# Second attention of a four-layer kernel: four heads at a time on strips of the TensorE array, with plain f32 keys and queries

## What was changed

Keys and queries stay plain f32: `ks`, its shuffles and the f32r split of the queries are gone, and the rotated keys are written once into `keys1`. Four heads are handled together. `s1` is split in two halves of two key tiles, with a head's 32 features on row strip j and both halves of the features accumulated; four strips write four PSUM banks. `su` sums the probabilities with ones on four column strips of 32, `o1` makes the values on four column strips, by halves of 32 features. The host lays out Wq and Wo accordingly. The diff, cut to its core:

```diff
-        for n in range(UNITS // 2):
-            for e in range(2):
-                order.append(("s1", 2 * n + e))
...
+            if n == B * E - 2:
+                order.append(("q1", 0))
+        for n in range(GROUPS):
+            order.append(("s1", n, 0))
+            if n < 3:
+                order.append(("ln1", 1, n))
+            if n:
+                order.append(("su", n - 1))
+            if n + 1 < GROUPS:
+                order.append(("q1", n + 1))
+            order.append(("s1", n, 1))
+            if n:
+                order.append(("o1", n - 1))
+            if n == 2:
+                order.append(("l1t", 1))
+            if n == G + 1:
+                order.append(("w1o", 0))
+        order += [("su", GROUPS - 1), ("w1p",), ("o1", GROUPS - 1), ("w1o", 1)]
...
@@ sync: 64 DMAs less
-            for i in range(G // 2):
-                sp.wait_ge(kl_sb, 2 * i + 2)
...
-                            sp.dma_start(stacked_half(0, 2 * i, j, part, half),
-                                         rot[HALF * j:HALF * (j + 1), 2 * i:2 * i + 2, half, 1 - part, :]
...
+            sp.dma_start(wo1, a["wo1"]).then_inc(in_wo, 16)
@@ GpSimd
-                        dst = src[:, 0, :] if n < G else rk1[:, n - G, half, :]
-                        nc.gpsimd.tensor_tensor(dst, src[:, 0, :], src[:, 1, :], op).then_inc(rkey_sb, 1)
-                elif kind == "s1":
-                    u = item[1]
-                    pool.wait_ge(clipped, u + 1)
...
-                    link(nc.gpsimd.tensor_tensor(half_sums, p4[:, 0:2, :], p4[:, 2:4, :], ALU.add))
...
-                    nc.gpsimd.tensor_tensor(sums[:, u % 4, :], half_sums[:, 0, :], half_sums[:, 1, :],
-                                            ALU.add).then_inc(summed, 1)
+                        nc.gpsimd.tensor_tensor(keys1[:, n // G, n % G, half, :], src[:, 0, :], src[:, 1, :],
+                                                op).then_inc(keys1_sb, 1)
@@ ScalarE, s1
+                    act.wait_ge(s1_ps, 2 * n + half + 1)
...
+                    for pair in range(2):
+                        nc.scalar.activation(pair_probs(n, half, pair), st2[pair][:, :].rearrange("p (h n) -> p h n", h=2),
+                                             ACT.Exp, scale=DK1 ** -0.5).then_inc(exp1, 1)
@@ VectorE
-                elif kind == "ks":
...
-                    nc.vector.tensor_tensor(rest, rest, rounded, ALU.subtract).then_inc(kl_sb, 1)
-                elif kind == "q1":
...
-                    nc.vector.tensor_tensor(qq[n % 2][:, 1, :], bank[6], qq[n % 2][:, 0, :].bitcast(f32),
-                                            ALU.subtract).then_inc(ql_sb, 1)
+                elif kind == "su":
+                    n = item[1]
+                    dve.wait_ge(sum_ps, n + 1)
+                    nc.vector.reciprocal(rs1[:, n % 2, :], bank[6][:, 0:S]).then_inc(rs1_sb, 1)
@@ TensorE
-                    for k in range(KT):
-                        for part in range(2):
-                            last = mm(st2[u % 2][:, k * S:(k + 1) * S], stacked(b, h)[:, k * P:(k + 1) * P],
-                                      qq[u // 2 % 2][:, part, (h % 2) * S:(h % 2 + 1) * S], start=(part == 0), stop=(part == 1))
+                    for part in range(2):
+                        last = mm(bank[7][:, part * S:(part + 1) * S], wq1[:, (2 * g + part) * P:(2 * g + part + 1) * P],
+                                  yT[:, b * S:(b + 1) * S])
...
+                elif kind == "s1":
...
+                        pe.wait_ge(exp1, 4 * n + 2 * half)
+                    for k in (2 * half, 2 * half + 1):
+                        for part in range(2):
+                            for j in range(4):
+                                r = 32 * j
+                                last = mm(bank[j][:, k % 2 * S:(k % 2 + 1) * S],
+                                          keys1[r:r + 32, b, g, part, k * P:(k + 1) * P], qq[n % 2][r:r + 32, part, :],
+                                          start=(part == 0), stop=(part == 1))
+                elif kind == "su":
...
+                    for k in range(KT):
+                        for j in range(4):
+                            last = mm(bank[6][32 * j:32 * j + 32, 0:S], ones[:, 0:32],
+                                      prob[:, 4 * (n % 2) + j, k * S:(k + 1) * S], start=(k == 0), stop=(k == KT - 1))
+                elif kind == "o1":
...
+                    for part in range(2):
+                        for k in range(KT):
+                            for j in range(4):
+                                w = (4 * g + j) * DK1 + part * HALF
+                                last = mm(bank[4 + n % 2][32 * j:32 * j + 32, part * S:(part + 1) * S],
+                                          v1[:, b * KT + k, w:w + HALF], prob[:, 4 * (n % 2) + j, k * S:(k + 1) * S],
+                                          start=(k == 0), stop=(k == KT - 1))
```

More of the change, by code:

```diff
@@ L45 @@
 RING = 8
-RING1 = 6
+GROUPS = B * G
+WHOLE = PAIRS - 2
 EARLY = 4
@@ L104, in build @@
         hT = reg_z[:, 2048:4096].rearrange("p (r f t) -> p r f t", r=2, f=FT)
-        oT1 = reg_z[:, :].rearrange("p (b a t) -> p b a t", b=B, a=PAIRS)
+        oT1 = reg_z[:, :].rearrange("p (b g w t) -> p b g w t", b=B, g=G, w=2)
         w1_at = next_at()
@@ L110, in build @@
         wv1 = reg_p[:, 7168:8192]
-        kst1 = [over(f"kst1_{i}", [P, H // 2, S2], f32r, at) for i, at in enumerate((w1_at, w2_at))]
         v1 = sb("v1", [P, CT, H * DK1])
@@ L125, in build @@
         wk1 = sb("wk1", [P, 2 * G, P])
-        sums = ctxT[:, :].rearrange("p (r q) -> p r q", r=4)
-        half_sums = v0[:, :, :, :].rearrange("p c h d -> p (c h d)")[:, 0:2 * S].rearrange("p (k q) -> p k q", k=2)
         reg_r_at = next_at()
@@ L130, in build @@
         cosT, sinT = reg_r[:, 0:S2], reg_r[:, S2:2 * S2]
-        qq = [over(f"qq{i}", [P, 2, 2 * S], f32r, at) for i, at in enumerate((wk1_at, reg_r_at))]
+        qq = [over(f"qq{i}", [P, 2, S], f32, at) for i, at in enumerate((wk1_at, reg_r_at))]
         maskb = sb("maskb", [P, C], u8)
@@ L211, in build @@
         h_ps, h_sb, y_ps, y_acc = sem("h_ps"), sem("h_sb"), sem("y_ps"), sem("y_acc")
-        rot_m, rkey_sb = sem("rot_m"), sem("rkey_sb")
-        kh_sb, kl_sb = sem("kh_sb"), sem("kl_sb")
-        kst_out = [[sem(f"kst{b}_out{i}") for i in range(2)] for b in range(B)]
+        rot_m, keys1_sb = sem("rot_m"), sem("keys1_sb")
         xbias, x_new = sem("xbias"), sem("x_new")
-        q1_ps, qh_sb, ql_sb = sem("q1_ps"), sem("qh_sb"), sem("ql_sb")
-        pv1, o1_sb = sem("pv1"), sem("o1_sb")
+        q1_ps, q1_sb = sem("q1_ps"), sem("q1_sb")
+        s1_ps, exp1, clipped = sem("s1_ps"), sem("exp1"), sem("clipped")
+        sum_ps, rs1_sb, o1_ps, o1_sb = sem("sum_ps"), sem("rs1_sb"), sem("o1_ps"), sem("o1_sb")
         sc_ps, sc_sb = sem("sc_ps"), sem("sc_sb")
@@ L265, in build @@
         left = list(tail[1])
-        kp_at = {1: 0, 2: 1, 4: 2, 6: 3, 9: 4, 10: 5, 11: 6, 12: 7}
+        kp_at = {1: 0, 2: 1, 4: 2, 6: 3, 8: 4, 10: 5, 12: 6, 13: 7}
         for n in range(B * E):
@@ L274, in build @@
             order.append(("yy", n))
-            if kp_at.get(n - 1, G) < G:
-                order.append(("ks", kp_at[n - 1]))
             if n < E:
@@ L310, in build, with pair_probs @@
                 norm[item] = 2 + len(norm)
[L312 to L327, removed]
+        def pair_probs(n, half, pair):
+            first = 4 * (n % 2) + 2 * pair
+            return prob[:, first:first + 2, half * 2 * S:(half + 1) * 2 * S]
         @block.sync
@@ L376, in _ @@
             sp.wait_ge(st_ps, UNITS)
-            for i in range(G // 2):
-                sp.wait_ge(kl_sb, 2 * i + 2)
-                for half in range(2):
-                    for part in range(2):
-                        for j in range(4):
-                            sp.dma_start(stacked_half(0, 2 * i, j, part, half),
-                                         rot[HALF * j:HALF * (j + 1), 2 * i:2 * i + 2, half, 1 - part, :]
[L384 to L395, removed]
+            sp.dma_start(wo1, a["wo1"]).then_inc(in_wo, 16)
             sp.wait_ge(fin, 1)
@@ L612, in _ @@
                     if n >= 2:
-                        act.wait_ge(st_ps, UNITS + 2 * n - 2)
-                    nc.scalar.activation(qq[n % 2][:, 0, :], bank[6], ACT.Copy).then_inc(qh_sb, 1)
+                        act.wait_ge(s1_ps, 2 * n - 2)
+                    nc.scalar.activation(qq[n % 2][:, :, :], bank[7].rearrange("p (w q) -> p w q", w=2),
+                                         ACT.Copy).then_inc(q1_sb, 1)
                 elif kind == "s1":
[L616 to L624, removed]
+                    _, n, half = item
+                    act.wait_ge(s1_ps, 2 * n + half + 1)
+                    if n >= 2:
+                        act.wait_ge(o1_ps, n - 1)
+                    elif n == 0:
+                        act.wait_ge(keys1_sb, 2 * GROUPS)
+                    for pair in range(2):
```

(137 more changed lines are left out.)

35 lines of the change are left out of this document (1 added, 34 removed).

## What the kernel has to compute

```python
lat = layer_norm(latents); ctx = layer_norm(context)
q = (lat @ Wq) -> heads;  k, v = split(ctx @ Wkv) -> heads
k = [k1 * cos - k2 * sin, k2 * cos + k1 * sin]          # k1, k2: halves of 32
attn = softmax(clip(q @ k.T * 64 ** -0.5, -11, 11))
out = (attn @ v) -> tokens @ Wo + bo
x = x + out
```

## Where the time went without the edit

| what | us |
|---|---|
| median of 3 runs (lowest, highest) | 297.33 (296.23, 317.6) |
| span of the profiled execution | 294.3 |
| TensorE matmul busy | 251.7 (86%) |
| VectorE busy | 203.5 (69%) |
| ScalarE busy | 130.7 (44%) |
| GpSimd busy | 121.0 (41%) |
| chain that ended last: TensorE, GpSimd, VectorE | 36%, 29%, 13% |

### Its profile

The page is one execution under the profiler, slowest core; times in us unless marked ns, Lnnn a source line. Parts: engine busy times, 40 slices in busy tenths (PEclk is TensorE's granted clock), DMA queues, the critical chain, the costliest instruction groups (busy, mean ns, idle before and its releaser), DMA issues.

```text
span 294.3 us, 4750 instructions
## 1 busy us (share of the span) xinstructions
PE 251.7 (86%) x1772; PEld 168.1 (57%) x1772; DVE 203.5 (69%) x393; ACT 130.7 (44%) x196; POOL 121.0 (41%) x129
## 2 busy tenths in 40 slices
PE   0532999999999899989999999967999999999841
PEld 0232333433345487867888798645677778767530
DVE  0761199988853325776769443899999986899673
ACT  0226344766679554335544342835455361635000
POOL 2319000000000002503324530697899996799710
PEclk9995799999999999999999999999999999999995
DMA  6956563287222000047056000056770000000001
GB/s 142 227 151 124 133 141 103 79 291 210 91 56 72 2 2 0 0 102 181 7 129 158 0 2 0 1 129 160 161 198 2 0 3 0 0 2 0 3 0 36
DMA packets 16059, 22.79 MB, mean 77 GB/s; under 512 B 2700, under 2 KB 8708, under 8 KB 15748
## 3 DMA queue, kind: packets, MB, share of 16 engines
q1 hardware_dynamic: 11790, 16.15, 23.2%
q10 hardware_dynamic: 4246, 6.34, 7.6%
HBM read 12.45 MB, written 1.45 MB: 47 GB/s over the span
## 4 chain that ended last, share of the span: by engine, by line
PE 36%; POOL 29%; DVE 13%; issue 8%; DMA 5%; ACTq 4%; ACT 3%; POOLq 1%; SPq 0%; DVEq 0%
PE b L879 22%; POOL v L497 15%; PE st L879 12%; POOL ctxT L500 10%; DVE nmax L704 6%; DMA reg_q<-q_scr 4%; ACTq L513 3%; POOL reg_p L489 2%; DMA q_scr<-reg_z 1%; POOL rstd L427 1%; ACT reg_p L608 1%; PE b L976 1%; ACT reg_p L576 1%; DVE reg_p L816 1%; DVE y L652 1%
## 5 line engine op out<-in xcount | busy, mean ns | idle before, releaser
L704 DVE TENSOR_REDUCE nmax<-b 128x1 f32<-128x512 f32 x64 | 41.3, 685 | 17.0 <-PE b L879 16.9
L497 POOL TENSOR_TENSOR v<-reg_p 128x512 f32<-128x512 f32 x32 | 45.1, 1410 | 18.8 <-DVE reg_p L841 15.2
L879 PE MATMUL b<-reg_p,v 128*9 128x256 f32 (+1 forms) x512 | 49.0, 380 | 1.1 <-ACT reg_z L582 1.1
L623 ACT ACTIVATE reg_p<-st 128x1024 f32<-128x1024 f32 x32 | 31.6, 1024 | 37.6 <-PE st L879 34.8
L594 ACT ACTIVATE reg_z<-st,b 128x256 f32<-128x256 f32 x64 | 27.8, 474 | 30.3 <-PE st L879 30.3
L576 ACT ACTIVATE reg_p<-st 128x1024 f32<-128x1024 f32 x32 | 31.9, 1022 | 9.5 <-PE st L879 6.7
L879 PE MATMUL st<-qq,kst 128*128 128x256 f32 x256 | 34.8, 289 | 0.0
L879 PEld LDWEIGHTS st<-qq,kst 128*128 128x128 f32 x256 | 31.6, 190 | 5.4 <-issue 4.6
L879 PEld LDWEIGHTS b<-w,reg_z 128*128 128x128 f32 x256 | 30.9, 192 | 4.6 <-issue 3.8
L879 PEld LDWEIGHTS b<-reg_p,v 128*9 128x9 f32 (+1 forms) x512 | 22.7, 113 | 18.2 <-issue 5.4
L841 DVE TENSOR_SCALAR reg_p<-reg_p 128x1024 f32<-128x1024 f32 x32 | 31.8, 1027 | 1.2 <-ACT reg_p L623 1.1
(11 more groups left out here) (155 smaller groups left out, 315.8 us busy)
## 6 DMA issues: line engine op xcount, KB each, us to landing
kst<-reg_p SPq DMA_DIRECT2D x48, 128.0 KB, 2.3
reg_k<-k_scr SPq DMA_DIRECT2D x6, 384.0 KB
w<-in_w ACTq DMA_DIRECT2D x1, 2048.0 KB, 9.1
kst<-reg_q SPq DMA_DIRECT2D x16, 128.0 KB, 2.3
reg_q<-q_scr SPq DMA_DIRECT2D x6, 192.0 KB
k_scr<-reg_z SPq DMA_DIRECT2D x6, 128.0 KB
ctxT<-in_ctxT SPq DMA_DIRECT2D x2, 256.0 KB, 9.1
reg_p<-in_wv ACTq DMA_DIRECT2D x1, 512.0 KB, 11.2
```

The source lines that it names most:

```text
L497: link(nc.gpsimd.tensor_tensor(half_sums, p4[:, 0:2, :], p4[:, 2:4, :], ALU.add))
L623: nc.scalar.activation(prob[:, u % RING1, :], st2[u % 2][:, :], ACT.Exp, scale=DK1 ** -0.5).then_inc(st_exp, 1)
L704: nc.vector.tensor_reduce(nmax[:, q, i:i + 1], bank[4 + mx % 2], AX.X, ALU.max, negate=True).then_inc(mx_done, 1)
L879: return nc.tensor.matmul(o, l, r, start=start, stop=stop)
```

## Measured

Faster: a run takes 2.8% less time than it did.

| | before | after |
|---|---|---|
| median, us | 296.99 | 288.62 |
| lowest, highest | 296.23, 317.6 | 287.72, 289.4 |
| span of the profiled execution | 294.3 | 286.9 |
| TensorE matmul busy | 251.7 | 250.9 |
| VectorE busy | 203.5 | 155.5 |

The ratio of after to before is 0.9715, with a 95% interval of 0.9667 to 0.9762: 2.8% faster, 8.4 us by the medians of the table. The 317.6 us was an execution in the chip's slower state, and without it the medians are 296.64 and 288.62, 8.0 us apart. TensorE works just as long as before; what fell is the work of the other three engines.

What follows compares the result with a forecast made beforehand. TensorE was taken to bound the second attention, GpSimd close behind. About 4.5 us from eight groups, 7 from start and end and 0.9 from queries were put together as about 11.5 us saved: 286 us, range 279 to 312.

Steps and rivals of the forecast that it cites:

- TensorE bounds two heads at 5.28 us a pair, GpSimd is close behind: Second attention, old kernel: TensorE sets the pace at 5.28 us a pair; GpSimd, adding probabilities, appears in the wait chain.
- If row strips run side by side, a group of four heads costs 10.0 us: Second attention: 20 x 0.44 + 0.92 for queries + about 0.3 for strip-form changes, against 10.6 us for two pairs.
- the strongest way to slower: Second attention: row-strip weight loads go one after another, 28 us more, kernel ends at 313 us; slower overall given 0.28.
- The start and the end of the second attention give 7 us more: Second attention outside its steady pairs: of 18 us, 11 stay; GpSimd sums, key rounding and shuffles go, saving 7.
- The expert stage keeps its TensorE work; 0.9 us of queries go: Expert stage before the second attention: full of TensorE work that stays; only one query pair less, 0.9 us.
- 4.5 for the groups: Second attention: 8 groups of four heads at 10.0 us instead of 10.6 save about 4.5 us.

## Review

### Why the direction held, and where the gain really was

The kernel went from 296.99 to 288.62 us; 286 had been forecast, within 279 to 312. Direction and size held, but the sum was made of terms of the wrong size, so that the forecast came as near as it did is in part luck.

**Main cause.** The change gains because two kinds of work leave the engines beside TensorE: GpSimd's sums of the probabilities, and the splitting of keys into a rounded part and a rest. Left out of the old kernel, the sums alone gave 9.1 us (287.49 us), the key split alone 5.7 (290.83), both 10.1 (286.06). The first is already more than the change's 8.4 us. The rest of the change did not add a net gain, as it pays for the sums on TensorE. With the sums taken over one key tile of four, the new kernel took 283.53 us and the old one, with both left out, 286.06: strips, fewer queries and dropped shuffles gave 2.5 us. The other three quarters of the sums on TensorE then cost 5.1 (288.62 less 283.53). They are 10.4 us of matmuls on four strips of 32 columns; about half of that shows, because without them TensorE waits for exponentials. On two strips of 64 columns, as the old kernel has them, the same matmuls made it 20 us slower (307.64 us in a single run, 287.49 with GpSimd's sums merely left out). No run puts GpSimd's sums or the split back into the new kernel, so what they would cost there is not shown.

**TensorE bounds two heads at 5.28 us a pair, GpSimd is close behind.** Right in the middle of the stage: with GpSimd's sums gone the pair was still 5.28 us. Incomplete at the start, where VectorE held pairs as well. GpSimd's additions stretched VectorE's clips (mean 1,027 ns, 690 without them) and the second batch's LayerNorm (2.10 us for two products, 0.60 without). The trace names GpSimd for 5.3 us of TensorE's waits, but 9.1 us went with the sums: counted from start to start those waits are 6.4 us, and two waits for VectorE's query subtraction 1.8 more.

**If row strips run side by side, a group of four heads costs 10.0 us.** They do: 32 score records of 256 columns in 1.94 us, 0.061 us each, where records of 128 columns with a weight load of the full array came at 0.11 us. So the strongest way to slower, loads one after another and 313 us, fell. The Trainium skill says in "TensorEngine Tiling (Array Packing)", section "Key Properties", that different tiles can load weights and multiply in parallel; the trace agrees, with 0.061 us a record. The size was off: four row-strip matmuls took 0.485 us and four of the sums 0.47, for 0.44 taken from nine-column strips of the first attention, and the queries 1.06 for 0.92. The group is 10.40 us, and eight of them save 1.3 us, not 4.5.

**The start and the end of the second attention give 7 us more.** They gave 2.5. This is the step that failed most. The old waits were there, and worth more than forecast: with sums and split left out of the old kernel, its stretch from the first scores to the last projection fell by 8.8 us (99.64 to 90.87). But the new order was not asked for its own waits. Groups of four heads with one set of score banks leave 3.15 us of TensorE idle in the first two groups, waiting for exponentials. Right behind it the granted clock was 0.64 and 0.75 for 5.5 us, partly at the lower of its two levels (1.2 for 2.4 GHz), which cost 1.6 us by the same groups' lengths later. At the end TensorE waits 0.91 us for VectorE before the last projection, where it was 0.43 before.

**The expert stage keeps its TensorE work; 0.9 us of queries go.** The stage is 3.5 us shorter. The query matmuls ahead of the first scores were 2.0 us, of which about 0.9 are left. Another 2.1 us are the key split: with its rounding and subtraction left out of the old kernel the stage fell from 78.99 to 76.89 us, and TensorE, which had stood still for 1.2 us there, did so no more. The trace of before showed one of these waits, 1.03 us at 127.8 us, and it was not looked at.

The sum itself was loose. Its terms as written, 4.5 for the groups, 7 for start and end and 0.9 for the queries, add up to 12.4 us and not to 11.5, and 8 x (10.56 - 10.02) is 4.3, not 4.5. Against the traces two terms were too large, by 3.2 us (4.5 for 1.3) and by 4.5 us (7 for 2.5), and one too small, by 2.6 us (0.9 for 3.5). They offset each other in part: forecast 11.5 us, measured 8.4 by the medians and 7.4 by the spans of the two traces.

### What to carry to other kernels

When GpSimd works beside VectorE, price its work also by what it does to VectorE's SBUF instructions: compare their mean with the shortest of the same form, before trusting a wait's name. A reduction that moves to TensorE should be packed as densely as the array allows: the three quarters of the sums that were new to TensorE are 20 us of its time on two strips and 10.4 on four, of which 5.1 showed in the kernel's time. And count a wait from start to start, as a part of it can hide behind the latency of the last matmul (5.3 us named, 6.4 us gone). And before a larger unit of work is forecast, write down what TensorE has to do while the first units' exponentials run.

### What the runs showed of the hardware

- VectorE instructions that read and write SBUF alone were stretched beside GpSimd's additions (mean 690 to 1,027 ns for 128x1024 f32 clips, 0.30 to 1.05 us for 128x128 products); those that read PSUM were not (reciprocal 1,749 ns with the additions, 1,754 without; subtraction 680 and 683). The other way round, a GpSimd operation on 128x2 values took 0.71 us while VectorE stood still and 1.69 us when it began beside a VectorE product of two SBUF inputs.
- f32 matmuls of 32 rows on four row strips into four banks: 16 of 256 columns in 1.94 us, 0.061 us a record. On four column strips of 32: 32 in 3.59 us, 0.056 us a record. A record of 256 columns on the full array took 0.265 us, so both forms ran four side by side.
- TensorE, 2.05 us busy in 5.2 us, came back at a granted clock of 0.64; with seven useless matmuls in those gaps it stayed at 1.00.
